# First attention body, steps 14 to 31: score products through two fixed pairs of PSUM banks instead of three in turn

## What was changed

`TURN` becomes `STEPS`, 32, so that no step of the first body reaches it. All its steps from 1 on then use ST for the transposed and S for the plain product, with the waits of the other bodies, and the claim of the fill pair at step `TURN` falls away. The branch for the turn stays in the text and is never taken.

```diff
     fill = lambda b, i: M[i] if b else M[1]
 
 
-    TURN = 14
+    TURN = STEPS
     turn = lambda step, plain: (k.fill_pair, ST, S)[(2 * (step - TURN) + plain) % 3]
```

## What the kernel has to compute

```python
q, k, v = split(x @ W_q.T), split(x @ W_k.T), split(x @ W_v.T)      # 16 heads of 16
attn = jax.nn.softmax(scale * jnp.einsum('bnqd,bnkd->bnqk', q, k), axis=-1)
o = jnp.einsum('bnqk,bnkd->bnqd', attn, v)
return o.transpose(0, 2, 1, 3).reshape(b, l, dm) @ W_o.T
```

## The kernel as it stood

| | before |
|---|---|
| median of 3 runs | 1136.5 us (1136.42 to 1136.93) |
| profiled execution, its own time | 1136.61 us |
| its span | 1134.8 us |
| mean granted clock of TensorE | 0.992 |
| TensorE busy | 1065.3 us (94%) |
| VectorE busy | 714.8 us (63%) |
| ScalarE busy | 625.4 us (55%) |
| L1703, row maxima on VectorE, x238 | 291.6 us, 1226 ns each |
| L1559, exponentials on ScalarE, x250 | 255.3 us, 1022 ns each |

### Profiler output for the unedited kernel

One profiled execution on the slowest core, in us unless ns is written; L12 is line 12 of the kernel. 1 busy time (PEld: TensorE's weight loads), 2 busy tenths in 40 slices (PEclk: granted clock), 3 DMA queues, 4 the chain that ended last, 5 costly groups with the idle time before them and its releaser, 6 DMA issues.

```text
span 1134.8 us, 18673 instructions
## 1 busy us (share of the span) xinstructions
PE 1065.3 (94%) x6962; PEld 726.0 (64%) x6962; DVE 714.8 (63%) x1069; ACT 625.4 (55%) x979; POOL 377.7 (33%) x314
## 2 busy tenths in 40 slices
PE   5679999999998889999999999999999999989968
PEld 2137887787865435666676666666666666647768
DVE  1257877676477787666666666765676665674242
ACT  0126767767666566555646555655564565564431
POOL 0014467455440742313222412331421242132243
PEclk9999999999999999999999999999999999999989
DMA  9992111101311522211311221121131122100000
GB/s 328 406 272 76 38 38 38 38 19 38 94 51 44 174 80 76 78 39 47 125 44 38 91 76 51 66 75 39 47 129 41 47 89 71 48 11 2 20 10 19
DMA packets 50137, 88.36 MB, mean 78 GB/s; under 512 B 9144, under 2 KB 21432, under 8 KB 47808
## 3 DMA queue, kind: packets, MB, share of 16 engines
q1 hardware_dynamic: 45568, 82.97, 21.7%
q10 hardware_dynamic: 4480, 4.20, 1.5%
HBM read 63.79 MB, written 23.09 MB: 77 GB/s over the span
## 4 chain that ended last, share of the span: by engine, by line
PE 66%; DVE 3%; ACT 3%; issue 3%; POOL 1%; POOLq 0%; ACTq 0%; DVEq 0%
PE fill_pair L81 13%; PE bank L1312 11%; PE fill_pair L82 10%; PE fill_pair L83 10%; PE score_pair L1300 8%; PE score_pair L1281 5%; PE bank L1320 2%; ACT probs L1559 1%; PE score_pair L81 1%; PE score_pair L83 1%; PE score_pair L82 1%; DVE act_t_lo L1729 1%; PE bank L1342 1%; DVE maxes L1703 1%; PE bank L1236 1%
## 5 line engine op out<-in xcount | busy, mean ns | idle before, releaser
L1703 DVE TENSOR_REDUCE maxes<-score_pair 128x2 f32<-128x1024 f32 x238 | 291.6, 1226 | 193.4 <-PE score_pair L1281 192.5
L1559 ACT ACTIVATE probs<-score_pair 128x1024 f32<-128x1024 f32 x250 | 255.3, 1022 | 201.6 <-PE score_pair L1300 201.5
L1868 POOL TENSOR_TENSOR hid_lo<-full_c,hid_hi 128x512 fp32r<-128x512 f32 x64 | 83.2, 1300 | 267.2 <-ACT hid_hi L1582 267.2
L81 PE MATMUL fill_pair<-act_t_hi,wt_hi 128*128 128x256 f32 x512 | 156.9, 306 | 1.4 <-DVE act_t_hi L1680 1.4
L82 PE MATMUL fill_pair<-act_t_lo,wt_hi 128*128 128x256 f32 x512 | 145.3, 284 | 0.0
L83 PE MATMUL fill_pair<-act_t_hi,wt_lo 128*128 128x256 f32 x512 | 145.1, 283 | 0.0
L1312 PE MATMUL bank<-probs,v 128*32 128x512 f32 x1024 | 137.3, 608 | 0.3 <-ACT probs L1559 0.2
L81 PEld LDWEIGHTS fill_pair<-act_t_hi,wt_hi 128*128 128x128 f32 x512 | 98.2, 192 | 59.8 <-issue 57.1
L1300 PE MATMUL score_pair<-stack_q,stack_k 49*128 49x512 f32 x500 | 124.4, 494 | 6.4 <-ACT probs L1559 6.3
L81 PE MATMUL score_pair<-up_hi,h_hi 128*128 128x512 f32 x256 | 104.7, 409 | 1.3 <-POOL h_lo L893 1.3
L83 PE MATMUL score_pair<-up_hi,h_lo 128*128 128x512 f32 x256 | 100.3, 392 | 0.0
(11 more groups left out here) (186 smaller groups left out, 2019.3 us busy)
## 6 DMA issues: line engine op xcount, KB each, us to landing
qk_scratch<-split SPq DMA_DIRECT2D x32, 512.0 KB, 2.8
stack_q<-qk_scratch SPq DMA_DIRECT2D x192, 64.0 KB, 2.2
stack_k<-qk_scratch SPq DMA_DIRECT2D x192, 64.0 KB, 2.2
stage<-wdd_t SPq DMA_DIRECT2D x8, 1024.0 KB, 9.4
stage<-wdu_t SPq DMA_DIRECT2D x8, 1024.0 KB, 11.7
xt<-x_t SPq DMA_DIRECT2D x8, 512.0 KB, 3.8
xres<-x SPq DMA_DIRECT2D x8, 512.0 KB, 5.3
wt_raw<-pieces SPq DMA_DIRECT2D x8, 512.0 KB, 4.2
```

The source lines that it names most:

```text
L81: pe.matmul(out, left[0], right[0], start=start, stop=False)
L1559: act.activation(probs[:, t % 2, 2 * jj:2 * jj + 2, :], pair[:, :, :], ACT.Exp, scale=DH ** -0.5).then_inc(exp_ready, 1)
L1703: dve.tensor_reduce(out[:, :, 4 * jj + t], pair[:, :, :], axis=AX.X, op=ALU.max).then_inc(max_ready, 1)
L1868: pool.tensor_tensor(out, value, hi, ALU.subtract)\
```

## Forecast, written ahead of the run

The prediction took the loop between TensorE and the readers of its PSUM pairs to set the pace in steps 14 to 31. Its terms, 34.6 - 30.6 - 0.5, gave 3.5 us slower: forecast 1140.0 us, range 1137.4 to 1143.0.

## Measured

New time over old: 1.0069, so slower.

The kernel with two fixed pairs takes 1142.8 us, the median of 20 runs (1138.81 to 1151.3), against 1136.46 us of 20 runs of the kernel before (1134.63 to 1138.05). The ratio is 1.0069, with a 95% interval of 1.0053 to 1.0085: slower by 0.5 to 0.9%. The two medians alone stand at 1.0056; the changed kernel's runs lie skewed to the long side, and their mean, 1144.3 us, is 8.1 us above that of the kernel before. The single runs also lie further apart: 12.5 us from the shortest to the longest, where the kernel before has 3.4 us.

A forecast was written before the change was run, and what follows sets the result against it.

The forecast's parts named there:

- Fixed pairs make each plain product wait for the maximum of the step before: First body, steps 14 to 31: product and maximum wait on each other, 1.82 us a step, 32.8 us for eighteen.
- VectorE's other work: Steps 14 to 31: centring exceeds VectorE's idle time by 0.8 us, adds, divisions and head-sum copy 1 us more; 34.6 us.
- Step 14 gains 0.5 us: First body, step 14: no 1.42 us wait for the copy of v, still one for step 13's exponential; gains 0.5 us.
- Nothing later takes the delay back: Bodies after the first: no slack to hide a delay, so the loss carries to the end at full size.
- Sum: 34.6 - 30.6 - 0.5 = 3.5 us: Steps 14 to 31: new stage time less old stage time less step 14's gain, 3.5 us slower; chance of slower 0.76.
- the stated range: Whole kernel: the predicted time lies between 1137.4 and 1143.0 us, around a forecast of 1140.0 us.
- The strongest way to the other side: Steps 14 to 31: full clock without the wait, 1.72 us a step, 1136.4 us, not slower; chance within 0.2% 0.18.

## Review

### Why the mechanism was right and the size too small

The main cause of the measured outcome, 6.3 us between the medians and a ratio of 1.0069, is the loop that a single pair for the plain products closes: product, 0.54 us until the maximum starts, 1.23 us of maximum, next product, 1.82 us in all. In five executions with fixed pairs and a full clock (one of them with spare TensorE products in steps 0, 1 and 5), steps 14 to 31 of the first body took 33.88 to 33.92 us, against 30.56 us in the trace with three pairs. With a second pair for the plain products alone they took 30.97 us, and the median fell from 1147.5 us to 1138.1 us on a chip where the kernel before has 1136.5 us; none of ten runs went beyond 1142.3 us, where five of six with fixed pairs took 1145 us or more. With a second pair for the transposed products alone the plain ones still came every 1.82 us, the median was 1142.5 us, and long runs remained (1145.2 and 1149.8 us). So both the slower steps and the long runs come with the single pair for the plain products. That part is shown.

By the traces the loop, less an earlier start of step 14, costs 2.8 us against the kernel before; the remainder of the traced 6.1 us comes mostly with falls of TensorE's clock. The 2.8 us compare with a stage that had a fall of its own: over steps 16 to 31, at full clock in both kernels, two fixed pairs took 30.2 to 30.3 us against 26.1 us, so the loop costs 4.2 us there.

The Trainium skill, "Perfetto Trace Analysis", section "Optimizing Tensor Performance", says that independent groups of matmuls should rotate through different PSUM banks so that reading one overlaps the next one's matmuls. The two runs with a second pair agree for the plain products, 30.97 us against 33.9 us, and for the transposed products show no gain. Here the pair with the slower reader needed it: 1.23 us for a maximum, 1.02 us for an exponential.

Point by point:

- *Fixed pairs make each plain product wait for the maximum of the step before, 1.82 us a step.* Right, to the hundredth.
- *VectorE's other work adds 0.8 us for the centring and 1 us for small work, 34.6 us for the stage.* Nearly right: 33.9 us, so 1.1 us instead of 1.8 us. At full clock the centring lengthened its loop from 1.82 to 2.42 us, 0.6 us, and the small work added 0.5 us in all.
- *Step 14 gains 0.5 us, since it need not wait for the copy of v.* Right: step 13 takes 1.61 to 1.62 us in the changed kernel, 2.15 us before.
- *Nothing later takes the delay back.* Right: the copy of v came 5.2 us late in the second body and 5.2 us late in the eighth.
- *Sum: 34.6 - 30.6 - 0.5 = 3.5 us.* This is the step that failed, by a term that it lacks: falls of the clock in the changed kernel, put at nothing. The clock entered only as a way to a better end: the fall to 0.83 in the kernel before would go away with the wait in front of it. The sum took the clock of the changed kernel as full. At full clock the loop and the early start come to 33.9 - 30.6 - 0.5 = 2.8 us. In the profiled execution, whose span is 6.1 us longer than before, a fall in steps 22 to 25 (0.66 over 10 us) left the stage 1.5 us longer, and a fall in steps 1 and 2, ahead of the changed steps, cost 1.4 us; the last 0.4 us lie ahead of the body and behind the stage. Of the 20 runs, the ten with a mean clock of 0.987 or less took 1142.7 to 1151.3 us and the ten with 0.991 or more 1138.8 to 1142.9 us, with a median of 1140.9 us, 4.4 us over the kernel before. That the median of all 20 lies just inside the stated range owes nothing to the sum, which has no such term.
- *The strongest way to the other side: the fall lengthened steps 14 and 15 by 1.5 us; without it, 1.72 us per step and not slower.* The wait did go, and the fall with it: the clock read 1.00 from 390 to 400 us in every trace of the changed kernel. But steps 14 and 15 had taken 4.43 us before, 1.2 us and not 1.5 us more than two later steps (3.27 us), and with fixed pairs they take 3.6 to 3.7 us. Steps 14 to 21, at full clock, took 1.84 us each.

That the clock takes part in the rest shows when TensorE's gaps are filled. With 33 spare products in steps 14 to 31, which nobody reads, and one more wait in step 14, at which the trace shows no idle time, five runs lay between 1141.2 and 1143.0 us at a mean clock of 0.988 to 0.992, while five of six runs of the changed kernel on the same chip took 1145 to 1149.3 us at 0.981 to 0.985. With 16 more in steps 0, 1 and 5 the time was 1140.3 us on another chip, 1.0040 times that of the kernel before, and the traced execution kept its full clock from step 0 to step 31.

In the traces of kernels with fixed pairs the falls come in steps 1 to 3, in steps 22 and later, or right behind the stage, while TensorE waits 0.2 to 1.4 us at a time for a reader of PSUM. The Trainium skill, "TensorE: Matmul & The Clock Gate", section "A second HAM failure mode: psum-queue depth-cycling", tells of a kernel in which brief idle times between matmul groups, from cycling through PSUM banks, made the clock change back and forth. The 0.66 over 10 us here, behind waits of 0.2 to 0.9 us, agrees in kind; that the single waits set it off is not shown, as four other executions of the same instructions kept a full clock in the stage.

What stays open: where the runs over 1144 us lose their time. None of them left a trace; every trace here is of an execution below 1143 us. Filling the gaps of steps 14 to 31 shrank the spread on the same chip, from 8.8 to 1.8 us. But filling only those of steps 0, 1 and 5, on another chip, gave the same median as filling both, 1140.3 us, and also left no run over 1144.3 us. That may speak for the early steps having a share, or for the chip, on which the changed kernel was not run without spare products. Steps 0 to 13 run the same code in both kernels, and yet 20 runs of the kernel before lie within 3.4 us, so falls there do not by themselves explain the long runs. And a low mean clock alone prices nothing: runs of the kernel before at 0.985 to 0.987 took 1134.8 to 1138.3 us, hardly other than its runs at 0.992. It matters where the fall lies.

### What to carry to other kernels

When a buffer is taken from a rotation, write down for each product which reader it now waits for; the loop of product, start of the reader and reader's duration can be read from any stretch that already works that way, and here it held to 0.01 us. The buffer belongs to the product whose reader is slowest: in steps 16 to 31 one more pair for the plain products was worth 2.9 us of 4.2, one more for the transposed ones nothing. A stage measured with a fall of the clock in it is no clean base for a difference: compare steps at the same clock. And a loop that leaves TensorE waiting in small pieces needs a term for the clock, with its uncertainty, in the sum and in the range.

### What the runs showed of the hardware

The granted clock fell in the changed kernel's stage although TensorE was never idle for more than 1 us at a time ahead of it: in the changed kernel its waits between 391 and 407 us are 0.2 to 0.9 us, and the clock then read 0.66 over 10 us, a mean of 1.00 and of 0.50, the lower of its two levels, at which it stood from 409 to 415 us. In four other traces of the same instructions it stayed at 1.00 over the whole stage. So the same code, in the same order, can take 33.9 or 35.4 us for these steps.

Work that nobody needs can pay: 33 spare products of 128x256 cost about 0.3 us in the changed steps, and on the same chip the median was 1142.6 us with them, against 1147.5 us without.
